# A conv attention block in seven-product matrix form: two value pairs in place of one between the key/query rows from the second image on, and the first image's preparation reordered

**Profiler page.** The page is one execution under the profiler, slowest core; times in us unless marked ns, Lnnn a source line. Parts: engine busy times, 40 slices in busy tenths (PEclk is TensorE's granted clock), DMA queues, the critical chain, the costliest instruction groups (busy, mean ns, idle before and its releaser), DMA issues.

```text
span 1899.0 us, 25717 instructions
## 1 busy us (share of the span) xinstructions
PE 1879.4 (99%) x9995; PEld 984.2 (52%) x9995; DVE 1238.8 (65%) x2397; ACT 901.7 (47%) x1194; POOL 627.9 (33%) x402
## 2 busy tenths in 40 slices
PE   8999999999999999999999999999999999999999
PEld 3644546455464644546445464554646445464454
DVE  6776766757566666765767667575666667657462
ACT  5553544635455353554635445354553535546251
POOL 2514234232343314334132343313433143341320
PEclk9999999999999999999999999999999999999999
DMA  4044250633506135171442506235071351615224
GB/s 177 23 85 138 42 153 28 127 96 56 167 8 158 58 67 156 23 167 34 90 133 45 150 29 137 85 60 162 13 159 52 67 155 24 166 34 95 84 45 111
DMA packets 350841, 173.66 MB, mean 91 GB/s; under 512 B 274920, under 2 KB 340480, under 8 KB 350720
## 3 DMA queue, kind: packets, MB, share of 16 engines
q1 hardware_dynamic: 350672, 172.02, 37.4%
q10 hardware_dynamic: 48, 0.01, 0.0%
HBM read 71.32 MB, written 33.55 MB: 55 GB/s over the span
## 4 chain that ended last, share of the span: by engine, by line
PE 92%; ACT 3%; DVE 3%; issue 3%; DMA 0%; ACTq 0%; DVEq 0%
PE bank L1038 30%; PE bank L1040 30%; PE bank L1039 30%; ACT top L447 2%; ACT uu L468 1%; DVE tmp L723 1%; PE bank L1153 0%; DVE st L645 0%; DVE top L736 0%; DVE xl L702 0%; PE bank L1181 0%; DMA vrow<-in_L_conv_proj_b 0%; DVE mid L762 0%; DVE bl L933 0%; DVE bl L937 0%
## 5 line engine op out<-in xcount | busy, mean ns | idle before, releaser
L1039 PE MATMUL bank<-ptl,uu 128*128 128x512 f16 x1024 | 388.1, 379 | 0.0
L1040 PE MATMUL bank<-pth,uu 128*128 128x512 f16 x1024 | 388.1, 379 | 0.0
L1038 PE MATMUL bank<-pth,uu 128*128 128x512 f16 x1024 | 388.1, 379 | 0.0
L1038 PE MATMUL bank<-xh,top 128*128 128x512 f16 x896 | 339.5, 379 | 0.5 <-DVE top L736 0.5
L1040 PE MATMUL bank<-xh,top 128*128 128x512 f16 x896 | 339.6, 379 | 0.0
L1039 PE MATMUL bank<-xl,top 128*128 128x512 f16 x896 | 339.6, 379 | 0.0
L354 POOL TENSOR_TENSOR top<-top 128x512 f32<-128x512 f32 x30 | 61.0, 2033 | 608.1 <-ACT top L415 608.1
L1038 PE MATMUL bank<-bh,xh 128*128 128x257 f16 x896 | 245.5, 274 | 2.2 <-DVE mid L762 1.6
L1040 PE MATMUL bank<-bh,xl 128*128 128x257 f16 x896 | 245.2, 274 | 0.0
L1039 PE MATMUL bank<-bl,xh 128*128 128x257 f16 x896 | 244.8, 273 | 0.0
L811 DVE SCALAR_TENSOR_TENSOR mid<-tmp,rsc,mid 128x1024 f16<-128x1024 f32 x128 | 179.0, 1408 | 45.5 <-ACT mid L497 45.5
(11 more groups left out here) (178 smaller groups left out, 2762.0 us busy)
## 6 DMA issues: line engine op xcount, KB each, us to landing
ob<-in_x SPq DMA_DIRECT2D x128, 256.0 KB, 3.6
out<-ob SPq DMA_DIRECT2D x128, 256.0 KB, 3.3
xs<-in_x SPq DMA_DIRECT2D x15, 2048.0 KB, 8.9
pth<-in_L_conv_qkv_w SPq DMA_DIRECT2D x8, 256.0 KB, 6.1
xs<-in_x SPq DMA_DIRECT2D x4, 512.0 KB, 7.8
pth<-mid SPq DMA_TRANSPOSE x128, 3.3
ptl<-mid SPq DMA_TRANSPOSE x128, 3.3
ptl<-in_L_conv_proj_w SPq DMA_DIRECT2D x1, 1024.0 KB, 10.3
```

Of the source, the lines that this page charges most:

```text
L1038: mm(dst, wh, mh, start=(start and k == 0), stop=False, skip_group_check=True)
L1039: mm(dst, wh, ml, start=False, stop=False, skip_group_check=True)
L1040: ins = mm(dst, wl, mh, start=False, stop=(stop and k == n - 1), skip_group_check=True)
```

**Timings so far.**

- median of 3 runs: 1904.28 us (1900.77 to 1905.15)
- the profiled execution's own time: 1900.83 us
- its span: 1899.0 us
- TensorE matmul busy: 1879.4 us (99%)
- VectorE busy: 1238.8 us (65%)
- ScalarE busy: 901.7 us (47%)
- GpSimd busy: 627.9 us (33%)
- mean granted TensorE clock: 0.998 of full speed

**Computes.**

```python
def _L0_conv_ref(x, gamma, beta, qkv_w, qkv_b, proj_w, proj_b):
    b, c, h, w = x.shape                         # 16, 512, 32, 32
    hn = _group_norm(x, gamma, beta)             # 32 groups
    qkv = jnp.einsum('bchw,oc->bohw', hn, qkv_w) + qkv_b[None, :, None, None]
    q, k, v = jnp.split(qkv, 3, axis=1)
    # each reshaped to (b, h * w, c)
    attn = jax.nn.softmax(jnp.einsum('bnc,bmc->bnm', q, k) * scale, axis=-1)
    out = jnp.einsum('bnm,bmc->bnc', attn, v)
    out = out.transpose(0, 2, 1).reshape(b, c, h, w)
    out = jnp.einsum('bchw,oc->bohw', out, proj_w) + proj_b[None, :, None, None]
    return x + out
```

**Modification.** From the second image on the front becomes `t0 u0 u1 t1 u2 u3` in place of `t0 u0 t1 u1 u2 u3`, and ScalarE, VectorE and GpSimd take their parts in a matching order; `t_low(b, 0, 1)` moves from between the parts of `t1` to between the parts of `u1`. In the first image the sums of the first half of x come before the maximum of A on VectorE, the transpose for that maximum comes ahead of the B products, the last B tile is read before the first key/query row, the sum of squares of B is taken one product earlier, GpSimd takes `u0` before `t1`, and three `t_low` steps stand one place later.

```diff
--- before.py
+++ after.py
@@ -47,7 +47,7 @@
 
 
     FRONT_0 = [("t", r) for r in range(TR)] + [("u", j) for j in range(UJ)]
-    FRONT = [("t", 0), ("u", 0), ("t", 1)] + [("u", j) for j in range(1, UJ)]
+    FRONT = [("t", 0), ("u", 0), ("u", 1), ("t", 1), ("u", 2), ("u", 3)]
     TABLES = []
     for front in (FRONT_0, FRONT):
         USES = []
@@ -385,7 +385,7 @@
             g.tensor_tensor(bs[:, :, 3, 0:CH], m12, bs[:, :, 1, 0:CH], ALU.subtract).then_inc(b_sums, 1)
 
             def one(b, last):
-                for kind, i in (FRONT_0 if b[1] == 0 else FRONT):
+                for kind, i in (("t", 0), ("u", 0), ("t", 1), ("u", 1), ("u", 2), ("u", 3)) if b[1] == 0 else FRONT:
                     if kind == "t":
                         t_sums(b, i)
                     else:
@@ -541,8 +541,8 @@
             x_high(b0, 1, 0)
             x_high(b0, 0, 1)
             x_high(b0, 1, 1)
-            b_tile(1)
-            b_tile(2)
+            for t in range(1, CT):
+                b_tile(t)
 
             def b_high():
                 act.wait_ge(b_sums, 4)
@@ -556,7 +556,6 @@
                 bn = nxt(b)
                 t_first(b, 0)
                 if b[1] == 0:
-                    b_tile(3)
                     a_high(1)
                 t_c11(b, 0)
                 if b[1] == 0:
@@ -575,22 +574,30 @@
                     u_high(b, 0)
                     u_shift(b, 0)
                 else:
-                    t_first(b, 1)
+                    u_first(b, 1)
                     u_high(b, 0)
                     u_shift(b, 0)
                     t_high(b, 0, 1)
+                u_c11(b, 1)
+                if b[1] > 0:
+                    t_first(b, 1)
+                    u_high(b, 1)
+                    u_shift(b, 1)
                     t_c11(b, 1)
-                    u_first(b, 1)
+                u_first(b, 2)
+                if b[1] > 0:
                     t_high(b, 1, 0)
-                u_c11(b, 1)
-                u_first(b, 2)
-                u_high(b, 1)
-                u_shift(b, 1)
+                else:
+                    u_high(b, 1)
+                    u_shift(b, 1)
                 u_c11(b, 2)
-                t_high(b, 1, 1)
                 u_first(b, 3)
+                if b[1] > 0:
+                    t_high(b, 1, 1)
                 u_high(b, 2)
                 u_shift(b, 2)
+                if b[1] == 0:
+                    t_high(b, 1, 1)
                 u_c11(b, 3)
                 u_high(b, 3)
                 u_shift(b, 3)
@@ -872,6 +879,18 @@
             dve.wait_ge(a_max, CT)
             v.tensor_reduce(am[:, :], amx[:, :].rearrange("p (a b) -> p a b", b=CT), axis=AX.X, op=ALU.max,
                             apply_absolute_value=True).then_inc(am_ready, 1)
+            def x_sums(p):
+                f = xf(p)
+                wait(dve, xf_done, CT, b0, 2 * p + 2)
+                v.tensor_tensor(f[:, 5, :], f[:, 2, :], f[:, 3, :], ALU.subtract).then_inc(x_sum, 1)
+                wait(dve, x_sum, 8, b0, 4 * p + 1)
+                v.tensor_tensor(f[:, 3, :], f[:, 3, :], f[:, 0, :], ALU.subtract).then_inc(x_sum, 1)
+                wait(dve, x_sum, 8, b0, 4 * p + 2)
+                v.tensor_tensor(f[:, 4, :], f[:, 2, :], f[:, 3, :], ALU.subtract).then_inc(x_sum, 1)
+                wait(dve, x_sum, 8, b0, 4 * p + 3)
+                v.tensor_tensor(f[:, 6, :], f[:, 4, :], f[:, 1, :], ALU.subtract).then_inc(x_sum, 1)
+
+            x_sums(0)
             dve.wait_ge(am_turned, 1)
             link(v.tensor_reduce(amt[:, :], bank[1][0:3, 0:P], axis=AX.X, op=ALU.max))
             v.tensor_scalar(amd[:, :], ident[0:3, 0:3], amt[:, 0:1], None, ALU.mult).then_inc(am_diag, 1)
@@ -885,17 +904,6 @@
             v.tensor_scalar(ta, ta, sc[:, 0:1], None, ALU.mult).then_inc(a_scale, 1)
             link(v.tensor_scalar(esc[:, :], si[:, 0:1], sg[:, 0:1], None, ALU.mult))
 
-            def x_sums(p):
-                f = xf(p)
-                wait(dve, xf_done, CT, b0, 2 * p + 2)
...
-
             def a_low(r):
                 w = slice(r * P, r * P + P)
                 dve.wait_ge(ah_done, 4 * r + 3)
@@ -907,7 +915,6 @@
                     v.scalar_tensor_tensor(out=al[:, k, 3:NP, w], in0=af[:, k, :, w], scalar=sc[:, 0:1],
                                            in1=ah[:, k, 3:NP, w], op0=ALU.mult, op1=ALU.subtract).then_inc(a_split, 1)
 
-            x_sums(0)
             x_sums(1)
             a_low(0)
             x0_low()
@@ -959,28 +966,23 @@
                     for k in range(3, 5):
                         t_part(b, 1, k)
                     out_shift()
-                    t_low(b, 0, 1)
                 for k in range(3):
                     u_part(b, 0, k)
-                if not first:
-                    t_low(b, 0, 0)
+                t_low(b, 0, 1 if first else 0)
                 u_part(b, 0, 3)
                 u_part(b, 0, 4)
-                if not first:
-                    for k in range(2):
-                        t_part(b, 1, k)
-                    t_low(b, 0, 1)
-                    for k in range(2, 5):
-                        t_part(b, 1, k)
                 for j in range(1, UJ):
                     for k in range(3):
                         u_part(b, j, k)
-                    if first and j < 3:
-                        t_low(b, 1, j - 1)
-                    if not first and j > 1:
+                    if j > 1:
                         t_low(b, 1, j - 2)
+                    elif not first:
+                        t_low(b, 0, 1)
                     u_part(b, j, 3)
                     u_part(b, j, 4)
+                    if j == 1 and not first:
+                        for k in range(5):
+                            t_part(b, 1, k)
                 for j in range(SJ):
                     s_part(b, j, 0)
                     if first and j == 0:
@@ -1080,7 +1082,7 @@
                     i, j = LEFT[p], RIGHT[p]
                     three(dst[:, :], lambda k: ((ah[:, k, i, w], al[:, k, i, w]), (xh[:, k, j, :], xl[:, k, j, :])), 2,
                           p not in (2, 3), p not in (1, 5)).then_inc(full["t"], 1)
-                    if b[1] == 0 and r == 0 and p == 7:
+                    if b[1] == 0 and r == 0 and p == 6:
                         pe.wait_ge(b_sq, CT)
                         mm(ps_small[:, 96:96 + CT], ones[:, :], bsq[:, :], start=True, stop=True).then_inc(bm_full, 1)
 
@@ -1167,15 +1169,14 @@
                 for o in range(CT):
                     ins = nc.tensor.transpose(bank[g % MB][:, o * P:o * P + P], w_p[:, o, t * P:t * P + P], ident[:, :])
                 ins.then_inc(set_full, 1)
+            pe.wait_ge(am_ready, 1)
+            nc.tensor.transpose(bank[1][0:3, 0:P], am[:, :], ident[:, :]).then_inc(am_turned, 1)
             pe.wait_ge(wv_in, 16)
             pe.wait_ge(wpt_read, CT)
             pe.wait_ge(at_read, CT)
             for t in range(CT):
                 for o in range(CT):
-                    if t == 0 and o == 1:
-                        pe.wait_ge(am_ready, 1)
-                        nc.tensor.transpose(bank[1][0:3, 0:P], am[:, :], ident[:, :]).then_inc(am_turned, 1)
-                    if t == 0 and o == 3:
+                    if t == 0 and o == 2:
                         pe.wait_ge(am_diag, 1)
                         mm(bank[1][:, P:P + 3], ones[0:3, :], amd[:, :], start=True, stop=True).then_inc(am_full, 1)
                     ins = mm(bank[(2 * CT + 2 + t) % MB][:, :], w_v[:, o, t * P:t * P + P], w_pt[:, o, :],
```

**Outcome.** Run time went up by 0.67%.

The changed kernel takes 1914.29 us (median of 6 runs, 1912.02 to 1917.07), the kernel before 1900.82 us (6 runs): ratio 1.0067, 95% interval 1.0055 to 1.0078. The profiled execution took 1912.02 us, its span is 1910.2 us, 11.2 us more than before.

What follows compares the result with a forecast made beforehand. TensorE, busy 99% of the span, was taken as the bound, so only its waits could be won and any new wait is paid in full: 1904.3 + 22 - 4 - 4 = 1918 us, range 1897 to 1938.

Steps and rivals of the forecast that it cites:

- The new wait: First score pair's second product: chain 12.0 us against 10.55 us, about 1.5 us in each of 15 images, 22 us.
- The other way out that was named: GpSimd's sums for `t1` escape the collision, chain of 10.5 us just fits, no new wait, 1896 us; chance of faster 0.22.
- The old wait: Product 3 of `t1` waits for a VectorE sum behind `t_low(b, 0, 1)`; this goes, winning 3.9 us over 15 images.
- The first image: Its reordering should remove the 2.3 us wait for x's low half and some smaller losses, some 4 us together.
- A lower granted clock after the new stalls: TensorE's clock, if lower after each new stall, would add to the 1918 us; no size given.

**Why the prediction was right on the main cause, and wrong on the first image.**

The main cause of the loss: from the second image on, the second key/query row (`t1`) has two value pairs behind it instead of three before the score products need it, and a VectorE instruction that nobody waits for at that moment (its first rounding remainder, 128x1536) runs beside GpSimd's third sum for that row and stretches it from 1.27 to 2.80 us. The sum stands in the chain that the first score pair waits for, and TensorE stands still 1.47 us in each of 15 images, 22 us. The new order alone, with the old first image, took 1918.3 us against 1900.74. With that instruction cut to two columns the kernel took 1892.06 us; with an instruction of the same length put back, writing to a scratch tile, 1915.3 us, the time of the change (1914.29).

- The new wait: predicted 1.5 us an image, a chain of 12.0 us behind the second row against room for 10.55. Measured 1.47 us: the chain took 11.95 us and the room was 10.54. This was right because the second row is now followed in the same way as the first one always was, by a pair with a remainder in it, and so it was finished with the same collision: the sums ended 7.5 us after the start of VectorE's last part, in the first row before the change and in the second after it.
- The other way out that was named, that the sums escape the collision, was sized well: the chain would then just fit, it was said, and the time be 1896 us. With the collision taken away (the instruction cut to two columns) the chain did fit, by 0.1 us, and the kernel took 1892.06 us. It only did not happen by itself.
- The old wait, of the last product of the second row for a VectorE sum: predicted as gone, and gone. Its size was taken too small, 3.9 us, from the idle time of TensorE (0.26 us an image). From matmul start to matmul start the loss was 0.42 us, and without either wait an image took 114.60 us against 115.03, so 6.4 us were won over 15 images.
- The first image: a gain of about 4 us was predicted, from the 2.3 us wait for x's low half and some smaller losses. This step failed in its mechanism, and that its number is near the 3.8 us of the profiled execution is luck. The wait went, but the first row started at 45.15 us, not earlier than the 44.96 us before, since the moved sums ran into GpSimd's own sums (1.7 us each in place of 0.69) and held up the maximum that TensorE waits for. In this pair of executions most of what was won is the clock: before, TensorE stood 2.28 us ahead of the row and then went at the lower level, as it did again near 70 us, and 3.4 us were lost by that; with the reordering those 2.28 us were filled by late B products, and the granted clock was 1.00 from 46 to 50 us and near 70.
- How much of the first image's gain lasts stays open. In the five profiled executions with the reordered first image the second image started 3.8, 3.1, 2.8, 1.1 and 0.9 us earlier than in the kernel before, and with the reordering alone the time fell by 2.7 us (1898.02 against 1900.74). All five show a clock of 1.00 from 46 to 50 us, and both with the old first image 0.57 or 0.58. But four of the five had a spell of lower clock elsewhere: 0.72 over 20 to 26 us in two, 0.89 over 30 to 46 in one, 0.81 over 70 to 74 in one. Nor is the clock shown to be the cause over all executions: the kernel before had spans of 1898.1 to 1900.7 us (median 1898.4) in the six where the mean granted clock was 1.000, and 1898.6 to 1901.6 (median 1899.1) in the eleven at 0.998, a difference of 0.7 us and not 3.4; the reordering alone had 1894.7 and 1896.6 in two at 1.000.
- A lower clock after the new stalls, which was said to add to the time, did not come: the mean granted clock of the changed kernel was 1.000 in the profiled execution and 0.998 or 0.999 in the five others, against 0.998 in the profiled one of the kernel before.

The sum then: 1899.0 - 3.8 + 15 x (1.47 - 0.42) is about 1911 us of span, measured 1910.2. The predicted 1918 us was 1904.3 + 13.7; the measured move is 12.7 us by the ratio. It came this near in part because two errors pull opposite ways: the old wait was taken 2.5 us too small, and the first image's gain 1.3 us larger than the 2.7 that the reordering alone won.

The Trainium skill's page "SBUF — State Buffer", section "Who interferes with whom", says that a VectorE instruction with two inputs in SBUF and a GpSimd instruction that reads SBUF exclude each other for the whole instruction, and that the one issued later blocks. The trace agrees with this within 0.15 us: the 128x1536 instruction, 1.75 us where it starts as a GpSimd sum ends, took 2.02 us where a sum ran on for 0.40 us behind its start, and GpSimd's next sum ended 1.14 us after it, nearly the length of one sum (1.27).

**What to carry to other kernels.**

When work is moved between two users of a result, count the room behind it in full: from the last input through every engine to the product that waits, with each instruction at the length that it has in the neighbourhood to which it goes, not at its mean. A VectorE instruction with two operands in SBUF that stands off the critical path can still lengthen it through GpSimd; where to put it is a question of what GpSimd does then. And a gain in a busy TensorE stage should be checked by where its first matmul starts: a wait that disappears from the view may only have moved ahead.

**What the runs showed of the hardware that was not expected.**

- A wait of 1.47 us in each of 15 images left TensorE's granted clock at 1.00 in the profiled execution, and in the kernel before a stop with 1.55 us of idle time near 90 us did too. With VectorE's two remainders of the second row moved behind the first part of the last value pair, TensorE stopped for 2.87 us in each of 15 images, and in 11 of them the clock fell to the lower level behind the stop. Those took about 119.05 us, the four others 117.37, so the lower clock made up 11 x 1.68 = 18.5 us of the 51.5 that this kernel lost.
- The length of the stop alone does not decide: the same 2.87 us were followed by full speed in four images. And ahead of the lower clock near 70 us TensorE had only one stop, of 0.68 us of idle time, behind 16 matmuls of one column, while after the change the same sequence with 0.77 us was followed by full speed.
- The collision between VectorE and GpSimd works both ways. Where GpSimd was first, VectorE's 128x512 sums took 1.71 and 1.65 us in place of 0.69; where VectorE was first, GpSimd's took 2.80 in place of 1.27. VectorE's parts that read one operand from PSUM and one from SBUF ran beside GpSimd's sums with no change to either (0.43 and 1.27 us).
